# Four layers of one fused program: early low halves of expert weights, a second pair's keys by halves, values from split weights

### What does this kernel compute?

```python
x = LN(x + linear_attention(x))      # layer 0
x = LN(x + golden_experts(x))        # layer 1: 8 experts, all computed, weighted by a router
x = LN(x + grouped_attention(x))     # layer 2
x = LN(x + top8_experts(x))          # layer 3: 32 experts of 96 columns, 8 picked per token
x = LN(x + latent_attention(x))      # layer 4: 16 heads of 16, rotary half, causal
x = LN(x + four_bit_ffn(x))          # layer 5
x = LN(x + differential_attention(x))# layer 6
x = LN(x + ternary_ffn(x))           # layer 7
```

```python
q = (x @ Wq).reshape(b, s, h, 2, dh);  k = (x @ Wk).reshape(b, s, h, 2, dh);  v = (x @ Wv).reshape(b, s, h, 2 * dh)
attn1 = softmax(q1 @ k1.T * scale);    attn2 = softmax(q2 @ k2.T * scale)
lam = exp(sum(lambda_q1 * lambda_k1)) - exp(sum(lambda_q2 * lambda_k2)) + 0.8
out = (attn1 - lam * attn2) @ v        # then a norm per head, times Wo
```

### What does the change do?

**Expert layers.** `d_hi` and `d_lo` of chunks 0 and 1 are moved ahead: ScalarE makes both `d_hi` after chunk 1's gates, GpSimd both `d_lo` before its first `scaled`. In the top-8 layer the weights of the first two groups become part of the prefetch and are loaded while the grouped attention's output product runs; the first steps of the routing on VectorE stand ahead of its first `mult`.

**Latent attention.** Pair 1's keys are staged by halves; the queries of its first head are issued by ScalarE after the first unit's copies, those of the second still by GpSimd. Units 4, 5 and 6 wait for just the part that they read.

**Differential attention.** v is made by `product3` from split weights, for both heads of a pair and two token tiles at a time (a job: 12 matmuls of 256 columns); GpSimd makes the split once a pair. `v_tok` takes the place of `x_feat`, which the closing before no longer writes. The order of units within a pair is head by head for each sequence. k and q of units 0 and 1 go to banks 4 to 7, with no v between; two v jobs follow after two scores of unit 0. The lambda rows are loaded into a part of `ctx_tok`.

```diff
     def pool_program(self, pool, down_w, wb_wait):
-            if self.started(k, 2):
+            if self.started(k, 4):
                 self.down_low(pool, k - 2, q - 2, down_w)
+        for k in range(2):
+            self.down_low(pool, k, k, down_w)
         self.turns(pool, turn)
...
             def after(k):                       # ScalarE, golden and top8, k == 1
                     act.wait_ge(down_loaded, 16)
+                    for early in range(2):
+                        ge.down_high(act, early, early, down_chunk)
...
 class TopPrefetch(Prefetch):
     def load(self, sp):
         sp.dma_start(self.t["w_router"][:], ...)
+        for g in range(2):
+            self.load_group(sp, g, g)
...
-        finish_layer(nc, env, "fin5", HC, hidden, down_t, out=...)
+        finish_layer(nc, env, "fin5", HC, hidden, down_t, out=..., whole=False)
...
             def _(sp):                          # latent attention
-                stage_k(sp, 1, slice(0, T), staged[1])
+                    stage_k(sp, 1, half_cols(half), second_staged if half == 0 else staged[1])
...
             def _(pool):
-                stage_q(pool, 1, 0, slice(0, T), q_staged[1])
                 stage_q(pool, 1, 1, slice(0, T), q_staged[1])
...
             def _(act):
+                    if n == 0:
+                        act.wait_ge(zeroed, 2)
+                        act.wait_ge(nope_low, 4)
+                        act.wait_ge(rope_low, 4)
+                        stage_q(act, 1, 0, slice(0, T), second_q_staged)
...
             def _(pool):                        # differential attention
+                split_v(0)
                 with pool.Fori(0, PAIRS - 1) as i:
                     for slot in range(2):
-                        pool.wait_ge(proj_made, i * (4 * PROJ) + (slot + 1) * 2 * PROJ)
+                        pool.wait_ge(q_made, i * TURN + (slot + 3))
                         pre.split_head(pool, i * 2 + (slot + 2), slot, i * 48 + 96)
+                    pool.wait_ge(v_made, i * TURN + TURN)
+                    pool.wait_ge(mixed_made, i * TURN + (TURN - 1))
+                    split_v(i + 1)
...
-                                last = nc.tensor.matmul(bank[7][:, k * P:(k + 1) * P], x_feat[:, c, t * P:(t + 1) * P],
-                                                        w[:, slot, 2, c, :], start=c == 0, stop=c == DC - 1)
+                def project_v(job, m):
+                    for k in range(2):
+                        t = 2 * m + k
+                        for c in range(DC):
+                            last = product3(nc, v_bank(job)[:, k * D:(k + 1) * D],
+                                            (env.x_hi[:, c, t * P:(t + 1) * P], env.x_lo[:, c, t * P:(t + 1) * P]),
+                                            (wv_hi[:, c], wv_lo[:, c]), start=c == 0, stop=c == DC - 1)
...
                         context(unit, u, (0, 1))        # TensorE's steady turn
-                            project(unit + 3, u + 3, 1)
+                                pe.wait_ge(k_low_made, unit + 4)
+                            project_v(unit + 2, (u + 2) % TURN)
                             score_pair(unit + 2, u % 2, 0)
                             score_pair(unit + 2, u % 2, 1)
-                            project(unit + 3, u + 3, 2)
+                            pe.wait_ge(v_read, unit + 3)
+                            project_q(unit + 3, u + 3)
...
-                for unit in range(2):                   # TensorE's opening
-                    for j in range(PROJ):
-                        project(unit, unit, j)
-                for qt in range(QT):
+                project_k(0, 0)
+                project_q(0, 0)
+                pe.wait_ge(w_split, 2)
+                project_k(1, 1)
+                project_q(1, 1)
+                for qt in range(2):
                     score_pair(0, 0, qt)
+                pe.wait_ge(v_split, DC)
+                for job in range(2):
+                    project_v(job, job)
+                for qt in range(2, QT):
+                    score_pair(0, 0, qt)
```

More of the change, by code:

```diff
@@ L1523, in _ @@
                         sp.wait_ge(ge.w_split, (g + 1) * CH)
[L1524 removed]
+                        pre.load_group(sp, g + 2, g % 2)
                     for m in range(CH):
@@ L2170, in four_bit_ffn @@
             up.close_block()
-        finish_layer(nc, env, "fin5", HC, hidden, down_t, out=env.out if env.last == 6 else None)
+        finish_layer(nc, env, "fin5", HC, hidden, down_t, out=env.out if env.last == 6 else None, whole=False)
 def differential_attention(nc, env, pre, nxt):
@@ L2222, in differential_attention @@
             rows = [slice(0, DH), slice(DH, P)]
+            k_bank = lambda unit: bank[4 + 2 * unit] if isinstance(unit, int) and unit < 2 else bank[7]
+            q_bank = lambda unit: bank[5 + 2 * unit] if isinstance(unit, int) and unit < 2 else bank[7]
+            v_bank = lambda job: bank[4 + job] if isinstance(job, int) and job < 2 else bank[7]
             @block.sync
@@ L2238, in _, with split_v @@
             def _(pool):
+                def split_v(pair):
+                    both = lambda a, c: a[:, c].rearrange("p (h e) -> p h e", h=2)
+                    for c in range(DC):
+                        nc.gpsimd.tensor_tensor(both(wv_hi, c), raw_v(c), pre.t["zeros"][:].to_broadcast([P, 2, HD]),
+                                                ALU.add).then_inc(v_rounded, 1)
+                    for c in range(DC):
+                        pool.wait_ge(v_rounded, pair * DC + (c + 1))
+                        nc.gpsimd.tensor_tensor(both(wv_lo, c), raw_v(c), both(wv_hi, c).bitcast(F32), ALU.subtract).then_inc(v_split, 1)
@@ new lines, in project_kq, with project_k @@
+                def project_kq(unit, u, j, out):
+                    slot, b = u % 2, u // 2 % 2
+                    cols = slice(b * HALF, (b + 1) * HALF)
+                    for c in range(DC):
+                        last = product3(nc, out, (w_hi[:, slot, j, c], w_lo[:, slot, j, c]),
+                                        (env.x_hi[:, c, cols], env.x_lo[:, c, cols]), start=c == 0, stop=c == DC - 1)
+                    return last
+                def project_k(unit, u):
+                    if not isinstance(unit, int) or unit > 2:
+                        pe.wait_ge(q_low_made, unit)
+                    project_kq(unit, u, 0, k_bank(unit)).then_inc(k_made, 1)
```

177 lines of the change are left out of this document (90 added, 87 removed).

### What did one profiled run look like?

The page is one execution under the profiler, slowest core; times in us unless marked ns, Lnnn a source line. Parts: engine busy times, 40 slices in busy tenths (PEclk is TensorE's granted clock), DMA queues, the critical chain, the costliest instruction groups (busy, mean ns, idle before and its releaser), DMA issues. The chain is left out here.

```text
span 1733.6 us, 28089 instructions
## 1 busy us (share of the span) xinstructions
PE 1569.3 (91%) x9914; PEld 1297.7 (75%) x9914; DVE 1059.9 (61%) x2033; ACT 879.3 (51%) x1964; POOL 467.5 (27%) x527
## 2 busy tenths in 40 slices
PE   7789989999999889998788789789999999997987
PEld 6568868788789778886466467568888888876966
DVE  2664446566575444444577632367878788786965
ACT  3343335565564333333567444256666666665634
POOL 0044534254252055453735041010101001001300
PEclk9799999999999889998899988789999999998999
DMA  4141101000000643310445020100000000001000
GB/s 121 35 130 50 49 24 45 19 0 18 0 1 1 184 118 98 97 49 1 67 56 64 11 75 1 52 19 10 19 9 18 18 9 18 9 1 51 2 1 25
DMA packets 76101, 68.24 MB, mean 39 GB/s; under 512 B 32176, under 2 KB 67208, under 8 KB 76016
## 3 DMA queue, kind: packets, MB, share of 16 engines
q1 hardware_dynamic: 71312, 62.73, 13.6%
q0 software_dynamic: 4704, 4.40, 2.1%
HBM read 56.46 MB, written 1.21 MB: 33 GB/s over the span
## 5 line engine op out<-in xcount | busy, mean ns | idle before, releaser
L2384 ACT ACTIVATE diff_att_probs<-psum,diff_att_neg_max 128x512 f32<-128x512 f32 x256 | 174.7, 696 | 27.5 <-DVE diff_att_neg_max L2446 27.5
L2446 DVE TENSOR_REDUCE diff_att_neg_max<-psum 128x2 f32<-128x1024 f32 x128 | 153.3, 1219 | 24.6 <-PE psum L2284 24.6
L1285 POOL TENSOR_TENSOR gqa_att_probs<-gqa_att_probs,gqa_att_inv_sum 128x128 f32<-128x128 f32 (+3 forms) x128 | 88.3, 721 | 161.6 <-DVE gqa_att_inv_sum L1419 161.6
L2305 PE MATMUL psum<-diff_att_v_tok,diff_att_mixed_t 128*128 128x128 f32 x1024 | 126.4, 277 | 0.8 <-ACT diff_att_mixed_t L2390 0.8
L2305 PEld LDWEIGHTS psum<-diff_att_v_tok,diff_att_mixed_t 128*128 128x128 f32 x1024 | 123.3, 194 | 4.4 <-issue 1.8
L485 POOL TENSOR_TENSOR ahead_w_hi<-ahead_w,ahead_zeros 128x512 fp32r<-128x512 f32 x16 | 16.7, 1041 | 382.1 <-DMA ahead_w<-in_L_attn_Wv 382.1
L905 POOL TENSOR_TENSOR top_scaled<-top_scaled,top_wb 128x512 f32<-128x512 f32 x48 | 65.5, 1369 | 116.9 <-DVE top_scaled L884 87.5
L1380 ACT ACTIVATE gqa_att_probs<-psum,gqa_att_neg_max 128x128 f32<-128x128 f32 (+3 forms) x128 | 66.7, 526 | 55.3 <-DVE gqa_att_neg_max L1413 55.2
L2458 DVE SCALAR_TENSOR_TENSOR diff_att_mixed<-diff_att_probs,diff_att_ratio 128x512 f32<-128x512 f32 x128 | 87.7, 748 | 1.1
L1696 POOL DMA_DIRECT2D mla_att_q_own<-mla_att_parts x144 | 71.3, 504 | 55.7 <-PE psum L1781 51.5
L884 DVE TENSOR_TENSOR top_scaled<-top_gate,psum 128x512 f32<-128x512 f32 x48 | 32.9, 687 | 86.4 <-PE psum L101 64.6
(11 more groups left out here) (496 smaller groups left out, 4862.1 us busy)
## 6 DMA issues: line engine op xcount, KB each, us to landing
top_wb<-top_w_dram SPq DMA_DIRECT2D x16, 384.0 KB, 3.9
golden_wb<-golden_w_dram SPq DMA_DIRECT2D x8, 512.0 KB, 4.9
top_wb<-top_w_dram SPq DMA_DIRECT2D x16, 256.0 KB, 4.2
mla_att_k_feat<-mla_att_parts SPq DMA_DIRECT2D x56, 64.0 KB, 4.6
mla_att_q_own<-mla_att_parts POOLq DMA_DIRECT2D x112, 32.0 KB, 3.9
top_w_nat<-in_L_ffn_w SPq DMA_DIRECT2D x16, 192.0 KB, 3.0
top_w_nat<-in_L_ffn_v SPq DMA_DIRECT2D x16, 192.0 KB, 4.2
top_down_w<-in_L_ffn_w SPq DMA_DIRECT2D x1, 3072.0 KB, 14.6
```

Of the source, the lines that this page charges most:

```text
L1285: last = nc.gpsimd.tensor_tensor(tile, tile, inv_sum[:, s, qt:qt + 1].to_broadcast([P, (qt + 1) * P]), ALU.mult)
L2305: last = nc.tensor.matmul(bank[6][:, qt * P:(qt + 1) * P], mixed_t[:, u % 2, kt, qt * P:(qt + 1) * P], v_tok[:, slot, b * QT + kt, :], sta ...
L2384: last = nc.scalar.activation(probs[:, qt, m, :], bank[2 * (qt % 2) + m], ACT.Exp, bias=neg_max[:, qt, m:m + 1], accum_out=row_sum[:, qt, ...
L2446: nc.vector.tensor_reduce(neg_max[:, qt, :], psum[:, 2 * (qt % 2):2 * (qt % 2) + 2, :], AX.X, ALU.max, negate=True).then_inc(maxed, 1)
```

### How long did it take before?

| | |
|---|---|
| runs, us | 1724.66, 1726.96, 1730.80 |
| the profiled execution, us | 1735.35 |
| its span, us | 1733.6 |
| mean granted TensorE clock | 0.953 |
| PE busy | 1569.3 us (91%) |
| DVE, ACT, POOL busy | 1059.9, 879.3, 467.5 us (61%, 51%, 27%) |
| DMA | 68.24 MB, mean 39 GB/s |

### What was predicted before the run?

TensorE (PE 91% busy) was taken as the bound in steady units, with waits in the opening, expert and latent layers. Terms summing to 50.9 us, subtracted from the 1726.96 us median, gave 1676 us, range 1663 to 1694.

### What happened to the run time?

Run time went down by 2.8%.

The changed kernel takes 1679.69 us (median of 4 runs, 1678.69 to 1680.52) against 1728.88 us for the kernel before (4 runs, 1724.66 to 1733.18): a ratio of 0.9715, with an interval of 0.9688 to 0.9742. On a second chip it was 1679.66 us (5 runs) against 1724.24 us (9 runs), 0.9750 with 0.9733 to 0.9767. The forecast was 1676 us, with a range of 1663 to 1694.

The account below looks back on a forecast made before the run.

Parts of the forecast that it names:

- Opening: Differential attention, first product to first transposes: 43.7 us to fall by 20.2 us, bounds 10 and 21.7.
- None of the terms is a share of the whole: Reason given for subtracting terms from the profiled execution (1735.35 us) from a median 8.4 us lower.
- rival of the slow clock: Differential attention's opening stays slow, its term 10 and not 20: 1686 us; chance 0.20 shared with the splits' rival.
- Steady units: Differential attention: v jobs of 1.44 us replace 1.99 us, 14.5 us saved, bounds 8 and 16.
- rival of bank 7: Differential attention: bank 7 bounds every unit, uncovered chain 3.5 us, 1778 us; chance 0.04 with like waits.
- Top-8 experts: Wait before the first down product shortened by early halves: 5.8 us saved, 2.6 us of wait left, bounds 4.5 and 8.
- I count nothing for the clock: Top-8 layer: no clock gain counted, since a 2.6 us wait for the router's weights is left.
- Golden experts: Golden layer's 4.00 us wait before the down product goes, clearing matmuls 0.9 us faster: 4.9 us saved.
- Closing: Closing before the differential attention, without `x_feat`: 1.5 us saved, bounds 1 and 1.5.
- Latent attention: Before pair 1: eight query issues fewer on GpSimd save 4.0 us, bounds 0 and 7.5.
- no loss unless it exceeds them: Latent layer: ScalarE's eight issues, priced 4.0 us, fit into the 7.49 us in which ScalarE stands idle.
- GpSimd's splits: Differential attention rival: splits slow the mix, 10 us over seven pairs, 1686 us; chance 0.20 shared with the slow opening.

Follow-up runs that it names:

- v_twice: The changed kernel with every v job of the differential attention made twice (24 matmuls instead of 12); 1725.66 us (one run).
- no_prefetch: The changed kernel without the prefetch of the top-8 layer's first two groups of weights; 1682.02 us (one run).
- pool_q: The changed kernel with the eight query DMAs of pair 1's first head given back to GpSimd; 1675.96 us, ratio 0.9700.
- pool_q_whole: The kernel pool_q with pair 1's keys staged whole again, only the finer waits left of the latent part; latent layer 176.11 us.
- split_at_once: The changed kernel without the wait that holds GpSimd's four value splits until the third mix is done; 1685.68 us (one run).

### Why was the prediction right, point by point?

*Opening: right in mechanism, size on the high side.* The banks replace the serial chain, and the first transposes came 23.9 and 21.4 us after the first product, where 23.5 was forecast. The working has a step that does not hold: four times six products at 2.6 us are not in their banks by 6.1 us. They took 5.9 us (1089.12 less the wait of 2.36, from 1080.89), since the granted clock was 1.00 there and not at the lower level. The other end of the difference failed: 43.7 us was taken from one execution with 0.62 of the clock, while the sum was subtracted from a median 8 us lower than that execution. "None of the terms is a share of the whole" was the step that failed: with 36.5 us, which two of three traces show, the term is 13 to 15 us. The rival of the slow clock did not come.

*Steady units: mechanism right, the term mis-sized.* 29 jobs of 1.98 became 30 of 1.61: 57.42 to 48.41 us, 9.0 and not 14.5. The price of 0.12 us came from a long run of like matmuls and missed the 0.1 us at either end of a short one, 30 x 0.18 = 5.4 us, which is the whole difference; v_twice shows it. A steady unit is 0.39 us shorter (13.82 to 13.43 us from one mix to the next), where 0.55 was named. The stretch gave 2 us more than the jobs, of which 0.7 is a shorter wait before unit 30 (2.31 to 1.58) and the rest is not explained. Neither copy nor subtraction came late, so the rival of bank 7 is out.

*Top-8 experts: too small.* The wait went from 8.37 us to between 1.2 and 2.5 in all eleven traces of the changed kernel and its variants, where 2.6 were worked out. But "I count nothing for the clock" failed: after the long stall before, the granted clock was 0.50 from 608.1 to 618.3 us, and after the short one (600.57 to 618.00) it was 1.00. From the clearing matmuls to the end of the layer 201.05 and 200.24 us became 198.15 and 198.09, 2 to 3 us on top of the 7 to 8 ahead of them. Of the latter about 1 us in the mean is the clock's level under the logits in the changed kernel's first trace (5.00 us for 7.04), which two of the eleven traces show and the others do not. That the prefetch was worth nothing was right (no_prefetch).

*Golden experts:* 5.9 for 4.9, with the wait gone as said. *Closing:* 1.6 for 1.5.

*Latent attention: the step that failed.* ScalarE's issues were priced like GpSimd's, 4.0 us that fit into the idle 7.49 and so are "no loss unless it exceeds them". They took 8.67, exceeded it, and pair 1 started about where it had before; without them it started 5.6 us earlier (pool_q). The gain of 4.0 was also priced by the wrong thing. It was not the number of issues that ended last: before the change the last query of head 1 was issued at 853.30 and landed at 860.76, 7.5 us later, where early ones took 2. The transfers were crowded, and what helped was to need fewer of them (pool_q_whole). The Trainium skill ("DMA: Bandwidth & Descriptors", "Issuing engines are not separate DMA queues") says that DMAs run on the same 16 DMA engines whichever engine started them. The traces agree as far as they go: with the keys by halves the last query of head 1 took 6.1 us to land with GpSimd as the queries' one issuer (pool_q), and 5.6 and 6.1 us with ScalarE as a second (the two traces of the changed kernel).

*GpSimd's splits:* the rival was true of the chip and avoided by the kernel, for the reason given: the wait for the third mix. Where they meet a mix, that mix takes 1.27 us longer (split_at_once). The Trainium skill ("GPSIMD Engine Reference", "Key points") names this contention for VectorE operations with two SBUF inputs, and the trace agrees. The price of 10 us was 6 to 9.

*Not forecast at all:* 2.5 us in the 4-bit layer, whose code is the same. It took 95.9 to 96.5 us in nine of eleven traces of the changed kernel and its variants, and 98.4 to 98.8 in the other two and in all three with the old code; the clock's level falls at other places in it. It is the clock that makes the two times: the granted clock of the layer is 0.89 in the nine and 0.87 in the other five (columns as above, first of the kernel before, then of the changed one):

```profile
998.35:1097.18 98.83, 92.83 (x483) 71.54 (x484) 36.85 (x90) 42.05 (x74) 26.64 (x18) 0.87 0.13 33
```

```profile
979.65:1075.98 96.33, 90.15 (x484) 69.75 (x484) 36.65 (x90) 41.84 (x74) 26.65 (x18) 0.89 0.14 34
```

The grouped attention is the same: 322.8 or 322.9 us in the four traces whose granted clock stays at the upper level through it, 324.2 to 325.6 in the ten where it falls there. What decides where the clock falls, and whether the change has a part in it, is open.

### What carries over to other kernels?

Take a term's two ends from executions of the same kind: a stretch that runs at the lower clock in one trace can run at the upper in the next, so trace before twice when such a stretch carries the sum. Price a short job by the start of its first matmul to the start of what follows, not by the pitch inside a long one. Before moving DMA issues to another engine, look at the time from issue to landing; if that has grown, ask for fewer bytes before the wait, not for another issuer.

### What did the runs show of the hardware?

- A query DMA of 8 x 4 KB is issued by GpSimd in 0.5 us each, steadily; ScalarE's eight took 0.63 to 1.98 us each (8.67 us from the first to the end of the last, 9.26 in the second trace) and SP's key transfers up to 4.1 each while transfers were crowded. GpSimd's issues did not lengthen in the same stretch; what grew there was the landing time, from 2 to 7.5 us ahead of pair 1.
- A GpSimd operation beside VectorE's mix (two SBUF inputs) slows both: the mix from 0.748 to 1.23 us each at most, GpSimd's own operation from 0.61 to 1.07 us.
- From the plain fp32 context products to a v job's split products, and from these to the scores, TensorE loses about 0.1 us at each seam: 0.22 us from one start to the next there, against 0.12 inside the job.
- One kernel's stretches with short waits run at either level of TensorE's clock from one execution to the next: the opening before took 43.68 us at 0.62 and 36.54 at 0.82, and the 4-bit layer, with unchanged code, 96 us at 0.89 or 98.5 at 0.87.
